# Expert jobs in five groups instead of three, rewritten order lists and four output buffers in a vision tower with a mixture of experts

## The edit

The lists of all engines are written anew: the stages of a step stand in another order, with parts of the dense stages (`up0`, `up1`, `down0`, `down1`, `conv`, `proj`) around and between the small ones (`score`, `value`, `turn`, `rows`, `rank`, the statistics of the layer norms), and the lists start at another point of the step. The expert jobs are in five groups in place of three, by the snapshots of the ranks after 12, 18 and 21 tiles and at the end. The first 31 jobs have rows from the first 12 tiles alone; 16 folds run between jobs 42 and 60, 8 between 60 and 69, 4 between 69 and 77, and 4 behind the last job. The tables of the first 31 jobs are made in five pieces in the main loop, behind `rank` of the tiles after the snapshot, and the others in five pieces between jobs once the drain is through. The output is written from four buffers (tiles of the main loop that are free by then) in place of two.

```diff
@@ -54,13 +54,16 @@
 CUTS = (TOKENS + CLS) // SLOTS + 1
 QUARTER = 96
 HALVES = TOKENS // (3 * QUARTER)
-A_TILES = 15
+SPLITS = (12, 18, 21)
+A_TILES = SPLITS[0]
 A_ROWS = TOP * (A_TILES * N + CLS)
 JOBS_FULL = -(-(A_ROWS - EXPERTS * (SLOTS - 1)) // SLOTS)
-JOBS_A = (A_ROWS - EXPERTS) // SLOTS + EXPERTS
-HALVES_A = A_TILES * N // (3 * QUARTER)
-PARTS = 3 * EXPERTS
-assert A_TILES * N % PATCHES == 0
+GROUPS_OF_JOBS = len(SPLITS) + 2
+PARTS = GROUPS_OF_JOBS * EXPERTS
+JOBS_ONCE = 24
+JOBS_AT = tuple((TOP * (a * N + CLS) - EXPERTS) // SLOTS + EXPERTS for a in SPLITS) + (JOBS,)
+HALVES_AT = (0,) + tuple(a * N // (3 * QUARTER) for a in SPLITS) + (HALVES,)
+assert all(a * N % PATCHES == 0 for a in SPLITS)
 SPREAD = 128.0
@@ -101,93 +104,95 @@
 
 ORDERS = {
     "sync": [
-        layer("mixed", 0), layer("mixed", 1), token("patches", 0, ahead=1), token("patches", 1, ahead=1),
+        layer("mixed", 0, behind=2), token("patches", 0), layer("mixed", 1, behind=2), token("patches", 1),
     ],
     "tensor": [
-        layer("router1", 1, behind=0), token("mix", 1, 1, 2, ahead=1), layer("router2", 1, behind=0),
-        layer("rows", 1, behind=0), token("down1", 0, ahead=1), token("proj", 1, 0, 1, ahead=1), layer("rank", 1, behind=0),
-        token("proj", 1, 1, 2, ahead=1), token("conv", 0, 0, 1, ahead=2), layer("mean1", 0, behind=-1),
-        token("up1", 1, 0, 7, ahead=1), token("conv", 0, 1, 2, ahead=2), layer("var1", 0, behind=-1),
-        token("up1", 1, 7, 8, ahead=1), token("var", 0, ahead=2), layer("rstd1", 0, behind=-1),
-        token("down1", 1, 0, 1, ahead=1), layer("gru0", 0, 0, behind=-1), layer("gru0", 0, 1, behind=-1),
-        token("down1", 1, 1, 2, ahead=1), token("rstd", 0, ahead=2), token("conv", 1, ahead=2),
-        token("up0", 0, 0, 2, ahead=2), layer("mean1", 1, behind=-1), token("up0", 0, 2, 3, ahead=2),
-        token("var", 1, ahead=2), token("up0", 0, 3, 8, ahead=2), layer("gru1", 0, 0, behind=-1),
-        layer("var1", 1, behind=-1), token("rstd", 1, ahead=2), layer("gru1", 0, 1, behind=-1),
-        token("down0", 0, 0, 1, ahead=2), token("up0", 1, 0, 3, ahead=2), token("down0", 0, 1, 2, ahead=2),
-        token("up0", 1, 3, 7, ahead=2), layer("rstd1", 1, behind=-1), token("query_key", 0, ahead=2),
-        layer("gru0", 1, 0, behind=-1), layer("mean2", 0, behind=-1), layer("gru0", 1, 1, behind=-1),
-        token("value", 0, ahead=2), token("score", 0, ahead=2), layer("var2", 0, behind=-1), token("up0", 1, 7, 8, ahead=2),
-        layer("rstd2", 0, behind=-1), token("down0", 1, 0, 1, ahead=2), layer("router1", 0, behind=-1),
-        token("turn", 0, 0, 2, ahead=2), layer("router2", 0, behind=-1), token("turn", 0, 2, 3, ahead=2),
-        token("down0", 1, 1, 2, ahead=2), layer("gru1", 1, 0, behind=-1), token("turn", 0, 3, 4, ahead=2),
-        layer("gru1", 1, 1, behind=-1), token("mix", 0, 0, 1, ahead=2), token("query_key", 1, 0, 1, ahead=2),
-        token("mix", 0, 1, 2, ahead=2), token("query_key", 1, 1, 4, ahead=2), token("value", 1, ahead=2),
-        token("proj", 0, ahead=2), token("score", 1, ahead=2), layer("rows", 0, behind=-1), layer("mean2", 1, behind=-1),
-        layer("rank", 0, behind=-1), token("up1", 0, 0, 2, ahead=2), layer("var2", 1, behind=-1),
-        token("turn", 1, 0, 1, ahead=2), token("up1", 0, 2, 5, ahead=2), token("turn", 1, 1, 2, ahead=2),
-        token("up1", 0, 5, 6, ahead=2), layer("rstd2", 1, behind=-1), token("turn", 1, 2, 4, ahead=2),
-        token("up1", 0, 6, 8, ahead=2), token("mix", 1, 0, 1, ahead=2),
+        token("mix", 0, 1, 2, ahead=1), token("query_key", 1, ahead=1), token("value", 1, ahead=1),
+        token("score", 1, ahead=1), token("proj", 0, 0, 1, ahead=1), layer("rows", 0, behind=0), layer("rank", 0, behind=0),
+        token("proj", 0, 1, 2, ahead=1), layer("mean2", 1, behind=0), token("up1", 0, 0, 2, ahead=1),
+        layer("var2", 1, behind=0), token("up1", 0, 2, 3, ahead=1), token("turn", 1, 0, 3, ahead=1),
+        token("up1", 0, 3, 4, ahead=1), layer("rstd2", 1, behind=0), token("turn", 1, 3, 4, ahead=1),
+        token("up1", 0, 4, 8, ahead=1), token("mix", 1, ahead=1), layer("router1", 1, behind=0),
+        layer("router2", 1, behind=0), layer("rows", 1, behind=0), token("down1", 0, ahead=1),
+        token("proj", 1, 0, 1, ahead=1), layer("rank", 1, behind=0), token("proj", 1, 1, 2, ahead=1),
+        token("conv", 0, 0, 1, ahead=2), layer("mean1", 0, behind=-1), token("up1", 1, ahead=1),
+        token("conv", 0, 1, 2, ahead=2), layer("var1", 0, behind=-1), token("down1", 1, 0, 1, ahead=1),
+        layer("rstd1", 0, behind=-1), token("var", 0, ahead=2), token("down1", 1, 1, 2, ahead=1),
+        layer("gru0", 0, 0, behind=-1), token("rstd", 0, ahead=2), token("conv", 1, 0, 1, ahead=2),
+        layer("gru0", 0, 1, behind=-1), token("up0", 0, 0, 3, ahead=2), layer("mean1", 1, behind=-1),
+        token("up0", 0, 3, 8, ahead=2), token("conv", 1, 1, 2, ahead=2), layer("var1", 1, behind=-1),
+        layer("gru1", 0, 0, behind=-1), token("var", 1, ahead=2), layer("gru1", 0, 1, behind=-1),
+        token("down0", 0, 0, 1, ahead=2), token("rstd", 1, ahead=2), token("down0", 0, 1, 2, ahead=2),
+        layer("rstd1", 1, behind=-1), token("up0", 1, 0, 4, ahead=2), layer("mean2", 0, behind=-1),
+        token("query_key", 0, ahead=2), token("value", 0, 0, 1, ahead=2), token("up0", 1, 4, 5, ahead=2),
+        layer("gru0", 1, 0, behind=-1), layer("gru0", 1, 1, behind=-1), layer("var2", 0, behind=-1),
+        token("value", 0, 1, 2, ahead=2), token("up0", 1, 5, 6, ahead=2), token("score", 0, ahead=2),
+        token("up0", 1, 6, 7, ahead=2), layer("rstd2", 0, behind=-1), token("up0", 1, 7, 8, ahead=2),
+        token("down0", 1, 0, 1, ahead=2), layer("router1", 0, behind=-1), layer("router2", 0, behind=-1),
+        token("turn", 0, 0, 2, ahead=2), layer("gru1", 1, 0, behind=-1), token("down0", 1, 1, 2, ahead=2),
+        token("turn", 0, 2, 3, ahead=2), layer("gru1", 1, 1, behind=-1), token("turn", 0, 3, 4, ahead=2),
+        token("mix", 0, 0, 1, ahead=2),
...
@@ -217,7 +222,7 @@
                ("mixed", 0), ("mean2", 0), ("square2", 0), ("var2", 0), ("rstd2", 0), ("router1", 0), ("router2", 0), ("weigh", 0), ("choose", 0),
                ("rows", 0), ("rank", 0), ("scatter0", 0), ("scatter1", 0)]
 DRAIN_STEP = 8
-FIRST_LEFT = (21, 8, 0)
+FIRST_LEFT = (21, 5, 0)
 
 
 def drain_entries():
@@ -238,8 +243,14 @@
 EXPERT_LAG2, EXPERT_LAG3, EXPERT_AHEAD = 1, 2, 1
 XS_RING, SMALL_RING, FOLD_RING, LEFT_RING = 4, 6, 3, 4
 WEIGHT_GAPS = (2, 2, 2, 2, 2, 2)
+TABLE_PARTS = 5
 EXPERT_STAGES = ("flip", "first", "second", "third")
-TAIL_STAGES = EXPERT_STAGES + ("tables", "weights", "pads", "open", "cls", "pair", "fold", "close")
+TAIL_STAGES = EXPERT_STAGES + ("tables", "weights", "pads", "open", "cls", "pair", "fold")
+
+
+def group_of(h):
+
+    return max(g for g in range(len(JOBS_AT)) if HALVES_AT[g] <= h)
 
 
 def expert_entries():
@@ -257,18 +268,30 @@
         if h == 1:
             entry.append(("cls", 0, 0, 1))
         entry.append(("fold", h - 1, 0, M))
-        yield entry if h != HALVES_A else entry[::-1][:1] + [("close", 0, 0, 1)] + entry[:1]
+        if h in HALVES_AT[1:-1]:
+            entry = [entry[-1], ("open", group_of(h), 0, 1), entry[0]]
+        yield entry
+
+
+def folds_by(it):
+
+    goal = 0.0
+    for g in range(len(SPLITS)):
+        a, b = JOBS_AT[g] + EXPERT_LAG3, JOBS_AT[g + 1] + EXPERT_LAG3
+        if it >= a:
+            goal = HALVES_AT[g] + (HALVES_AT[g + 1] - HALVES_AT[g]) * min(1.0, (it - a + 1) / (b - a))
+    return int(goal) + (1 if goal else 0)
 
 
 def tail_entries():
 
     drain = list(DRAIN)
-    yield "tables", 0, 0, 1
     for n in range(3 * M):
         yield "weights", n, 0, 1
         yield from drain[:WEIGHT_GAPS[n]]
         drain = drain[WEIGHT_GAPS[n]:]
-    late = [("tables", 1, 0, 1)] + [("pads", e, 0, 1) for e in range(EXPERTS)]
+    late = [("pads", e, 0, 1) for e in range(EXPERTS)]
+    tables = [("tables", p, 0, 1) for p in range(TABLE_PARTS)]
     folds = list(fold_entries())
     folded = 0
     for it, expert in expert_entries():
@@ -276,18 +299,18 @@
             yield e
             if drain and n % 2 == 1:
                 yield drain.pop(0)
-            elif not drain and late and n == 3:
+            elif not drain and tables and n == 1:
+                yield tables.pop(0)
+            elif not drain and late and n == 3 and len(tables) < TABLE_PARTS:
                 yield late.pop(0)
-        if it >= JOBS_A + EXPERT_LAG3:
-            goal = 1 + HALVES_A * (it - JOBS_A - EXPERT_LAG3 + 1) // (JOBS - JOBS_A)
-            while folded < min(goal, HALVES_A):
-                yield from folds[folded]
-                folded += 1
+        while folded < min(folds_by(it), HALVES_AT[-2]):
+            yield from folds[folded]
+            folded += 1
     for e in folds[folded:]:
         yield from e
 
 
```

(142 more changed lines are left out.)

223 lines of the change are left out of this document (111 added, 112 removed).

## The computation

```python
# x: (16, 3, 384, 384); D = 256, 576 patches an image, 9216 tokens, and one cls token an image
patches = x.reshape(B, C, nH, P, nW, P).transpose(0, 2, 4, 1, 3, 5).reshape(B, nH * nW, C * P * P)
h = layer_norm(patches @ conv_w.T + conv_b) * ln_w + ln_b + sinusoidal_pe
identity = h
h = ffn(h)                                   # 256 -> 1024 (gelu) -> 256
h = windowed_attention(h) + identity         # windows of 64 tokens, 8 heads of 32
h = ffn(h) + h
h = concatenate([cls_tok, h], axis=1)
h = h + mingru(mingru(layernorm(h)))         # two recurrent layers along the image's 577 rows
# mixture of experts: 6 experts, each token goes to the best 2
f = layernorm(h)
logits = softmax(relu(f @ router_w1 + router_b1) @ router_w2 + router_b2)
top_w, top_i = top_k(logits, 2); w = softmax(top_w)
expert_out[e] = relu(relu(f @ w1[e] + b1[e]) @ w2[e] + b2[e]) @ w3[e] + b3[e]
return h + sum(expert_out[top_i] * w)
```

## Where the time went without the edit

| quantity | before |
|---|---|
| median of 3 runs | 2386.45 us (2382.49 to 2390.94) |
| the profiled execution | 2386.59 us, its span 2384.5 us |
| PE busy | 2105.1 us (88%) |
| DVE busy | 1741.9 us (73%) |
| ACT busy | 1380.9 us (58%) |
| POOL busy | 1042.8 us (44%) |
| mean granted clock of TensorE | 0.931 |
| fold loads `yt`, and residual loads | 32 of 576 KB, 32 of 288 KB |
| stores of the output | 32 of 288 or 289 KB |

### Profiler output for the unedited kernel

The page is one execution under the profiler, slowest core; times in us unless marked ns, Lnnn a source line. Parts: engine busy times, 40 slices in busy tenths (PEclk is TensorE's granted clock), DMA queues, the critical chain, the costliest instruction groups (busy, mean ns, idle before and its releaser), DMA issues. The chain is left out here.

```text
span 2384.5 us, 54828 instructions
## 1 busy us (share of the span) xinstructions
PE 2105.1 (88%) x20464; PEld 1419.4 (60%) x20464; DVE 1741.9 (73%) x3873; ACT 1380.9 (58%) x2556; POOL 1042.8 (44%) x1085
## 2 busy tenths in 40 slices
PE   1989899898998989989899899989985788999982
PEld 1556566565665656656566566656653566777861
DVE  3667858778587786867869688696886767666972
ACT  2556556666556565665666666566654655665640
POOL 4234362553615536154361543625432356434663
PEclk9999899998999989999899999999997899999995
DMA  4000110111101111011110111000002324336869
GB/s 147 21 21 28 35 41 8 41 41 35 41 8 41 41 35 41 8 41 41 38 38 10 39 41 41 34 16 34 21 22 87 89 92 123 112 107 193 262 199 241
DMA packets 77190, 152.42 MB, mean 64 GB/s; under 512 B 9420, under 2 KB 52728, under 8 KB 73480
## 3 DMA queue, kind: packets, MB, share of 16 engines
q1 hardware_dynamic: 61896, 107.83, 15.0%
q0 software_dynamic: 15040, 41.11, 4.9%
HBM read 88.39 MB, written 60.51 MB: 62 GB/s over the span
## 5 line engine op out<-in xcount | busy, mean ns | idle before, releaser
L407 PE MATMUL bank<-x_h,wah 128*128 128x384 f16 x1056 | 357.3, 338 | 21.9 <-DVE x_l L1044 21.4
L408 PE MATMUL bank<-x_l,wah 128*128 128x384 f16 x1056 | 357.4, 338 | 0.0
L409 PE MATMUL bank<-x_h,wal 128*128 128x384 f16 x1056 | 357.3, 338 | 0.0
L688 POOL TENSOR_TENSOR hid_l<-full,hid_h 128x384 f16<-128x384 f32 x192 | 183.5, 958 | 307.3 <-ACT hid_h L940 307.3
L407 PE MATMUL bank<-hid_h,wah 128*128 128x384 f16 x768 | 257.3, 335 | 24.0 <-issue 24.0
L938 ACT ACTIVATE full<-bank,col 128x384 f32<-128x384 f32 x384 | 220.8, 589 | 89.6 <-PE bank L409 88.0
L408 PE MATMUL bank<-hid_l,wah 128*128 128x384 f16 x768 | 257.1, 335 | 0.0
L409 PE MATMUL bank<-hid_h,wal 128*128 128x384 f16 x768 | 256.7, 334 | 0.0
L1477 POOL DMA_INDIRECT chosen_rows<-ey,goes_to x156 | 155.1, 994 | 192.2 <-ACT ey L1588 162.1
L674 POOL TENSOR_TENSOR pat_l<-raw,pat_h 128x2304 f16<-128x2304 f32 x24 | 109.4, 4558 | 279.8 <-ACT pat_h L933 279.8
L1712 DVE TENSOR_SCALAR clipped<-bank,job_b 128x256 f32<-128x256 f32 x312 | 136.3, 478 | 102.3 <-ACT eh_h L1579 101.3
(11 more groups left out here) (312 smaller groups left out, 6397.5 us busy)
## 6 DMA issues: line engine op xcount, KB each, us to landing
raw<-patches SPq DMA_DIRECT2D x24, 1152.0 KB
xs<-sorted_rows SPq DMA_DIRECT2D x78, 258.0 KB, 2.8
yt<-chosen_rows SPq DMA_DIRECT2D x32, 576.0 KB, 5.3
residual_dram<-hin SPq DMA_DIRECT2D x24, 384.0 KB, 3.0
staged<-residual_dram SPq DMA_DIRECT2D x32, 288.0 KB, 6.2
out<-ob SPq DMA_DIRECT2D x16, 289.0 KB
staged<-layer_weights SPq DMA_DIRECT2D x6, 768.0 KB, 4.4
out<-ob SPq DMA_DIRECT2D x16, 288.0 KB, 6.7
```

The costliest lines, as they stand in the source:

```text
L407: pe.matmul(o, wh, xh, start=(k == 0), stop=False)
L408: pe.matmul(o, wh, xl, start=False, stop=False)
L409: mm = pe.matmul(o, wl, xh, start=False, stop=(k == len(terms) - 1))
L688: pool.tensor_tensor(hid_l[:, k % CH, m, :], full[:, plan_full[stage, k, m][0], :], hid_h[:, k % CH, m, :], ALU.subtract).then_inc(S[stage ...
```

## Timing with the edit

The kernel now needs 0.85% less time.

The changed kernel takes 2365.73 us (median of 7, 2358.91 to 2372.41) against 2384.18 us of the kernel before (median of 7): 18.5 us less by the medians; the ratio of the runs is 0.9915, 95% interval 0.9899 to 0.9931, which is 20 us. The forecast was 2312 us. Twenty of the 75 us are there. The profiled execution has a span of 2364.0 us, against 2384.5.

The account below looks back on a forecast made before the run. It took TensorE (PE) to have the most work in the main loop, and DMA bytes to price the folds at the end. Main loop 25, handover 10 and folds 40 sum to 75 us, giving 2312 us, range 2270 to 2348.

Parts of the forecast that it names:

- the folds: Jobs and end of the kernel: moving folds between jobs and smoother flow with four output buffers, together 40 us gained.
- The handover: Switch to the experts: PE's 8.1 us waits for expert_i and eh_l, with tables made elsewhere, give 10 us back.
- The end: Behind the last job: eight folds of 5.2 us each, by bytes at 227 GB/s, move between jobs, 42 us less.
- the four buffers: Folds: smoother flow with four output buffers, 6 us gained.
- The toll that folds take on the jobs they run between: Jobs with folds: 28 folds and 33 jobs ask about 290 GB/s against 263 measured, so 8 us taken off.
- The lists: Main loop: dense products around small ones regain 2 of 14 us lost per step, 25 us over 12 steps.

## Review

### Why the prediction was wrong

The change gains 20 us, ratio 0.9915 (0.9899 to 0.9931), where 75 us were forecast. The main cause: the fold schedule gains 15 us, and the earlier cut of the drain (what is left of the last tiles when the main loop ends), which came with the new lists, loses 16 us. With the fold schedule alone put back the kernel took 2381.5 us, ratio 0.9978; with the drain cut alone put back it took 2351.4 us, ratio 0.9846 (0.9824 to 0.9868). So the change gives back about as much at the handover as its folds bring. The new lists are worth about 10 us, and some 11 us are left for the finer job groups and the four output buffers, if the parts add up; these were not run alone. The direction, faster, was right, but the gain is under 1%, and the same time had been given a chance of 0.04. By the marks of the profiled executions three terms missed by nearly as much each: the main loop gave 8 of 25 us, the handover with the drain lost 8 where 10 were to be gained, and the folds gave 21 (38.4 at the end less 17.5 in the jobs) of 40.

**The handover, forecast at 10 us gained, is the step that failed.** The handover is the stretch in which PE goes from the last tiles to the first expert products. I took PE's waits of 8.1 us for `expert_i`, the table that tells which expert a job has, and of 8.1 us for `eh_l` for time that would come back when the tables are made in other places. The wait for `eh_l` is not in the handover at all: in the kernel before it ends at 1986.6 us, more than 100 us behind the first expert output. Two more things were wrong. First, I read over one number of the diff, `FIRST_LEFT = (21, 5, 0)` in place of 8. It moves three stages of the last tile but one (its first recurrent layer in two parts, and the split behind it) from the main loop into the tail. The handover took 87.7 us in the kernel with the cut of 8 and 93.2 us with the cut of 5, with fewer products in it, and the jobs up to job 25, which share PE with the drain and have those products more, took 168.0 us in place of 160.2: 13.3 us together. The timeline shows where the first part goes. Each engine works in the order of its list, and with the cut of 5 the norm of the last tile stands behind the last weight piece. These are DVE and ACT of the changed kernel (start, duration, engine, line):

```profile
1850.65 1.92 DVE L1736 TENSOR_SCALAR b3f<-b3f 1x1536 f32<-1x1536 f32 x2
1852.60 1.93 DVE L1739 CAST b3hl<-b3f 1x1536 f16<-1x1536 f32 x2
1854.57 1.75 DVE L1741 TENSOR_TENSOR b3hl<-b3f,b3hl 1x1536 f16<-1x1536 f32 x1
1856.34 0.95 DVE L1177 SCALAR_TENSOR_TENSOR lz<-lz,bank 128x768 f32<-128x768 f32 x1
```

```profile
1857.39 0.84 ACT L1025 ACTIVATE ln_h<-lz 128x768 f16<-128x768 f32 x1 [8.45 <-DVE lz L1177]
1858.14 1.01 ACT L1699 ACTIVATE xt<-bank 128x1024 f16<-128x1024 f16 x1
```

The copy `xt` of the first job's rows stands on ACT behind the norm `ln_h`, that waits for `lz`, and `lz` stands on DVE behind 5.7 us of work on the last bias. PE waits 12.3 us at that place. In the kernel with the cut of 8 this `lz` stands on DVE ahead of the last two weight pieces (1845.5 us), and PE's longest wait in the handover is 9.4 us. That this order is the reason for the longer handover is read from the trace; the runs tried the cut as a whole. Second, making the first tables early gained nothing: with the cut of 8 and the tables in one go at the start of the tail the kernel took 2347.1 us, ratio 0.9822 (0.9807 to 0.9838), 4 us less than with the pieces in the main loop (2351.4 us), with intervals that overlap. The pieces make one step of the main loop 3.4 us longer (147.5 against 150.9 us), with 2.5 us more work on DVE; in one go at the start of the tail they made the handover with the drain only 2.1 us longer. PE's wait for `expert_i` there is 9.7 us, and with the pieces in the main loop it still waits 6.5 us at the same products, in its own sequencer by the trace: taking one wait away uncovers the next, so it is worth about 3 us.

**The end, forecast at 42 us less, came near it, in part by luck.** The stretch from the last expert output to the end fell from 68.5 to 30.1 us, 38.4 us. But with the fold schedule alone put back it was 62.8 us, so the eight folds that no longer follow the last job are 32.7 us of it, 4.1 us each, where I had 5.2 us from the bytes of a fold and 227 GB/s. The other 5.7 us came with the rest of the change, about what I had put for the four buffers (6 us). In the end of the kernel before, GpSimd waited 24.8 us for output buffers and 11.3 us for loads; with four buffers and the same twelve folds it waited 1.9 us for buffers and 27.4 us for loads. Buffers and job groups were not run apart.

**The toll that folds take on the jobs they run between, forecast at 8 us, was mis-sized and put down to the wrong thing.** The stretch from job 25 to the last expert output grew from 272.0 to 289.5 us, 17.5 us. I held the bytes to be its limit, and had 28 folds beside 33 jobs in 170 us (with the jobs' own 107 GB/s that makes about 300 GB/s, not the 290 I wrote). They run beside 36 jobs, and from 2120 to 2335 us DMA moved 237 GB/s on average, less than the 263 that I took for the most. With the residual load and the output store of each fold cut to an eighth, DMA's mean share in the stretch was 0.57 in place of 0.71, and it still took 288.1 us. In the changed kernel PE is busy 279.5 of the 290 us at a clock of 0.97, in the kernel before 268.8 of 272 us at 0.99:

```profile
2044.00:2334.00 290.00, 279.53 (x2498) 219.96 (x2496) 224.76 (x470) 172.09 (x355) 153.49 (x132) 0.97 0.71 204
```

```profile
2044.00:2316.00 272.00, 268.75 (x2444) 213.31 (x2441) 206.12 (x450) 172.50 (x353) 134.35 (x122) 0.99 0.61 181
```

So 7 us are idle time of PE, 11 us are a longer busy time. For the latter there is a measure: with the drain cut put back the same products of this stretch took 272.5 us at a clock of 1.00 (x2497), 7 us less than at 0.97, so of the 11 us some 7 are the clock and 4 the products of the added folds. The idle time is made of short waits for the sum `ys` of GpSimd (5.4 us), for `eh_l` of DVE (3.1 us) and for rows (1.3 us), and I haven't told them apart by a run.

Both losses have a place that the forecast had no term for. The loads of a group of folds may start only when all expert rows of its jobs are written. GpSimd waited 2.2, 8.1 and 7.0 us for loads before the first sums of the three groups between the jobs and 1.2 us before the second of all, and for the other 24 under 0.1 us. PE waited for the first sum of the first and second group (1.6 and 2.9 us), and there the clock fell; first two windows of the changed kernel, then the second place in the kernel with the cut of 8:

```profile
2130.00:2150.00 20.00, 18.41 (x141) 14.12 (x138) 12.21 (x25) 9.27 (x19) 10.83 (x9) 0.83 1.05 271
2240.00:2250.00 10.00, 8.34 (x50) 6.28 (x51) 5.72 (x10) 2.70 (x5) 7.29 (x6) 0.66 1.07 293
```

```profile
2230.00:2240.00 10.00, 7.05 (x66) 5.69 (x67) 8.14 (x14) 3.99 (x9) 7.52 (x6) 1.00 1.06 296
```

20 us at 0.83 and 10 us at 0.66 lose some 7 us, an estimate, which is nearly all that the clock cost in the stretch. With residual loads and stores cut, the waits for loads at the second and third group were still 7.5 and 6.6 us; the large load of each fold was whole in that run, so it is left open as a cause. In the kernel with the cut of 8 PE had waits of 1.6 to 1.9 us at these places and the clock stayed at 1.00. That kernel spent 6.3 us less in this stretch, which its edit doesn't touch; that part of the 16 us thus hangs on the clock, and why it fell in one kernel and not in the other isn't shown.

With the transposes of every fold issued twice, 11.1 us more PE time, the kernel took 2369.8 us, ratio 0.9913 (0.9897 to 0.9930), the same as the changed kernel. The stretch grew by 3.7 us at a clock of 1.00 against the changed kernel's 289.5 us at 0.97, and by 10.0 us against the 283.2 us of the kernel with the cut of 8, whose clock was 1.00. The Trainium skill says under "TensorE: Matmul & The Clock Gate", Part 1, that the gate is set by how busy PE has been. That the clock fell right behind waits of PE agrees with it; that it did not fall behind a wait of 2.35 us in the kernel with twice the transposes, or behind those of 1.6 to 1.9 us above, these rows do not explain.

**The lists, forecast at 25 us, are worth about 10.** The place was right: from 660 to 960 us, two steps of the main loop, PE is busy 278.1 us in place of 282.5 us, at a clock of 0.98 in place of 0.94. But the holes moved and grew. PE waited 1.7 and 3.0 us before it turned the rows for the scatter (ended by ACT, `full`) and 1.5 us twice for `x_l`; now the first wait is gone, and those for `x_l` are 3.0 and 2.2 us. By the lists, `proj` was put behind `score`, where it covers the one and no longer the other. The two steps have 21.9 us of holes in place of 17.6. PE's longest waits in these two steps, first before and then changed:

```profile
PE bank L892 <- ACT full L946: 4.7, 2, 3.0
PE bank L407 <- DVE x_l L1044: 2.9, 2, 1.5
```

```profile
PE bank L430 <- DVE x_l L1076: 5.2, 2, 3.0
PE bank L917 <- ACT rh L1050: 2.9, 4, 0.7
```

With the lists and the drain cut of before put back the kernel took 2361.4 us, with the new lists and the same cut of 8 it took 2351.4 us. Ten us is thus the worth of the lists by the medians; the intervals of the two ratios, 0.9867 to 0.9909 and 0.9824 to 0.9868, just touch, so its size is rough. The forecast took 14 us of loss in a step and 2 of them as gained, since DVE's sequence hardly changes. The longer waits for DVE's `x_l` fit that reason, which no run tested, and 2 us a step was still too much.

**The range**, 2270 to 2348 us, was too narrow: its upper end is a gain of 38 us, which left room for the lists and the handover to come to nothing, but not for the handover to cost time and for the folds to give half. The kernel with the cut of 8 and the tables in one go, 2347.1 us, lies at its edge. What share of its 40 us the four buffers and the finer groups have, apart from the fold schedule, was not isolated.

### What to carry to other kernels

Read every constant of a diff that says where one phase ends and the next begins, and list what it moves: here one number of three lost as much, 16 us, as the new fold schedule gained. Work that is put "between" busy stretches costs there what it makes others wait and what it does to PE's clock, which can be more than its own time and need not be its bytes; price it from a stretch that already has such work, and count how often it has to start anew. A wait that ends last at a handover is worth only the distance to the next wait at the same place: here 3 of 9.7 us.

### What the runs showed of the hardware that I had not expected

The granted clock can differ between kernels whose mean PE load is alike. In the stretch of the jobs with folds PE was busy 279.5 of 290 us at a clock of 0.97 in the changed kernel, and 272.5 of 284 us at 1.00 with the drain cut put back, 96% both times; the loss sat in 30 us, right behind two waits of 1.6 and 2.9 us. So an experiment that adds PE work has to be held against a kernel with the same clock: 168 more small float32 transposes seem to cost 3.7 us against the one and 10.0 us against the other.

A float32 to float16 cast of DVE, 0.35 us when nothing is in its way, took 5.30 us beside five GpSimd instructions in a row. DVE and GpSimd of the changed kernel:

```profile
1023.55 5.30 DVE L1074 CAST hid_h<-full 128x384 f16<-128x384 f32 x1
1028.88 0.56 DVE L1076 TENSOR_TENSOR hid_l<-full,hid_h 128x384 f16<-128x384 f32 x1
1029.35 0.35 DVE L1074 CAST hid_h<-full 128x384 f16<-128x384 f32 x1
```

```profile
1023.51 1.78 POOL L720 TENSOR_TENSOR hid_l<-full,hid_h 128x384 f16<-128x384 f32 x2
1025.26 1.64 POOL L763 TENSOR_TENSOR lr_l<-lz,lr_h 128x768 f16<-128x768 f32 x1
1026.85 1.77 POOL L720 TENSOR_TENSOR hid_l<-full,hid_h 128x384 f16<-128x384 f32 x2
```

The cast ends with the last of the long ones, not with the first. The Trainium skill says under "SBUF — State Buffer", "SBUF: two separate sides", that DVE and GpSimd share a pair of ports under an exclusive lock, which the one that starts first has for its whole instruction. The trace agrees in that DVE is held, and shows it held over five instructions in place of one. All the casts of this kind together took 139.5 us in the changed kernel and 112.0 us before (192 each), which is 27.5 us of more busy time on DVE, busy 29 us longer in all; they took 138.7 us with the drain cut alone put back and 111.3 us with the lists of before as well, so the longer casts come with the new lists. That it lengthened a step is not shown: in this step PE had no wait for DVE of over 0.6 us right behind it.
